# Separate step tables for turns, result copies, row casts and additions, and 13 casts of h on VectorE instead of 6

## The edit

Five tables that were formulas are written out, and the set of steps in which VectorE makes the cast of h is another. Nothing else differs: the same instructions run, but seven casts of 128x512 go from ScalarE's queue to VectorE's, and the side jobs stand behind other steps.

```diff
-        DVE_HIGH, DVE_HIGHS_FROM = 0, 6
+        DVE_HIGHS = {23, 26, 29, 30, 32, 34, 37, 39, 40, 41, 42, 43, 46}
...
-        XE_TURN_AT = {HCH * m - 5: m for m in SPARSE_UNITS}
-        XE_HIGH_AT = {n + 2: m for n, m in XE_TURN_AT.items()}
-        XE_LOW_AT = {n + 3: m for n, m in XE_TURN_AT.items()}
-        COPY_OUT_AT = {HCH * (m + 1) + 2: m for m in range(UNITS - 1)}
-        TURN_AT = {max(KEPT_AT - 2 + 2 * m, HCH * (m + 1)): m for m in range(UNITS - 1)}
-        COMBINE_AT = {min(n + 3, STEPS - 1): m for n, m in TURN_AT.items()}
+        XE_TURN_AT = {15: 5, 18: 6, 22: 7, 26: 8}
+        XE_HIGH_AT = {17: 5, 21: 6, 25: 7, 29: 8}
+        XE_LOW_AT = {17: 5, 21: 6, 24: 7, 29: 8}
+        COPY_OUT_AT = {12: 1, 15: 2, 17: 3, 23: 4, 28: 5, 31: 6, 34: 7, 37: 8, 42: 9, 46: 10}
+        TURN_AT = {12: 0, 15: 1, 16: 2, 18: 3, 21: 4, 27: 5, 30: 6, 32: 7, 36: 8, 42: 9, 45: 10}
+        COMBINE_AT = {15: 0, 16: 1, 18: 2, 20: 3, 26: 4, 30: 5, 33: 6, 35: 7, 37: 8, 44: 9, 47: 10}
...
         def by_dve(n):
-            return n % HCH == DVE_HIGH and n >= HCH * DVE_HIGHS_FROM
+            return n in DVE_HIGHS
```

## The computation

```python
x = x + xattn(layernorm(x), ctx)              # x: 2 x 512 tokens, 128 channels
xt = layernorm(x).reshape(1024, 128)
gates = softmax(xt @ Wg)                      # 8 experts
idx1, idx2 = best and second best expert of each token
w1, w2 = gate1 / (gate1 + gate2 + 1e-9), gate2 / (gate1 + gate2 + 1e-9)
xe[idx, pos] = xt                             # capacity 512 slots per expert
h  = gelu(xe @ W1 + b1, approximate=False)    # 128 -> 512
ye = h @ W2 + b2                              # 512 -> 128
out = ye[idx1, pos1] * w1 * keep1 + ye[idx2, pos2] * w2 * keep2
x = x + out
```

## Baseline

| what | value |
|---|---|
| median of 3 runs | 149.08 us (148.94 to 149.40) |
| profiled execution, its own time | 149.56 us |
| its span in the trace | 147.8 us |
| busy in the span: PE / DVE / ACT / POOL | 125.6 / 105.9 / 90.3 / 94.6 us |
| 104 to 112 us: PE / DVE / ACT busy | 6.81 / 4.65 / 5.39 us of 8.00 |
| 128 to 136 us: PE / DVE / ACT busy | 8.00 / 5.81 / 6.20 us of 8.00 |
| cast of h on ScalarE (L632) | 42, mean 598 ns |

### Its profile

The page is one execution under the profiler, slowest core; times in us unless marked ns, Lnnn a source line. Parts: engine busy times, 40 slices in busy tenths (PEclk is TensorE's granted clock), DMA queues, the critical chain, the costliest instruction groups (busy, mean ns, idle before and its releaser), DMA issues.

```text
span 147.8 us, 2961 instructions
## 1 busy us (share of the span) xinstructions
PE 125.6 (85%) x1053; PEld 95.7 (65%) x1053; DVE 105.9 (72%) x228; ACT 90.3 (61%) x170; POOL 94.6 (64%) x138
## 2 busy tenths in 40 slices
PE   6786689859999989999999887969696999999930
PEld 2345457647878767877678666758484877878710
DVE  1478986969999559548998938476564857749573
ACT  4254525143335397589959667575849688797950
POOL 8739999986778767740017777789755465572360
PEclk9999999999999999999999999999999999999997
DMA  4894004453413331051001323462001000001822
GB/s 115 256 345 150 0 7 118 131 144 92 106 42 107 95 95 48 18 155 27 0 0 36 53 39 52 58 40 13 0 18 32 18 17 23 9 8 30 251 71 74
DMA packets 15789, 10.69 MB, mean 72 GB/s; under 512 B 1456, under 2 KB 14384, under 8 KB 15776
## 3 DMA queue, kind: packets, MB, share of 16 engines
q1 hardware_dynamic: 14464, 8.67, 20.2%
q0 software_dynamic: 1024, 1.49, 6.8%
q10 hardware_dynamic: 288, 0.37, 1.0%
HBM read 7.39 MB, written 3.74 MB: 75 GB/s over the span
## 4 chain that ended last, share of the span: by engine, by line
PE 31%; POOL 19%; DVE 19%; issue 11%; ACT 6%; DMA 3%; POOLq 0%; DVEq 0%; ACTq 0%; SPq 0%
PE score L1054 5%; POOL w_lo L482 4%; PE score L1056 4%; PE score L1055 4%; PE bank L1056 4%; PE bank L1054 4%; PE bank L1055 4%; DVE shifted L773 3%; PE bank L1293 3%; POOL shifted L556 2%; DVE h_lo L815 2%; ACT score L625 2%; POOL xrow L497 2%; POOL w_hi L479 2%; DMA shifted<-mixed_rows 2%
## 5 line engine op out<-in xcount | busy, mean ns | idle before, releaser
L815 DVE TENSOR_TENSOR h_lo<-score,h_hi 128x512 fp32r<-128x512 f32 x48 | 32.7, 687 | 22.3 <-ACT h_hi L632 22.0
L625 ACT ACTIVATE score<-score,pb 128x512 f32<-128x512 f32 x48 | 31.7, 661 | 11.4 <-PE score L1056 10.8
L611 ACT ACTIVATE probs<-bank 128x512 f32<-128x512 f32 x24 | 13.5, 596 | 23.7 <-PE bank L1125 23.7
L632 ACT ACTIVATE h_hi<-score 128x512 fp32r<-128x512 f32 x42 | 25.1, 598 | 1.3
L543 POOL DMA_INDIRECT mixed_rows<-xn,row_of x16 | 15.8, 990 | 11.8 <-DVE xn L983 8.1
L482 POOL TENSOR_TENSOR w_lo<-w_raw,w_hi 128x512 fp32r<-128x512 f32 x16 | 20.6, 1285 | 1.3
L1054 PE MATMUL bank<-h_hi,w_lo 128*128 128x512 f32 x48 | 19.3, 403 | 0.2 <-DVE h_lo L815 0.2
L1056 PE MATMUL bank<-h_hi,w_hi 128*128 128x512 f32 x48 | 18.9, 394 | 0.0
L1055 PE MATMUL bank<-h_lo,w_hi 128*128 128x512 f32 x48 | 18.8, 391 | 0.0
L523 POOL DMA_INDIRECT X<-x_rows,row_of x8 | 8.4, 1051 | 14.9 <-DVE row_of L945 12.8
L1125 PE MATMUL bank<-cst,shifted 128*128 128x128 f32 x96 | 13.5, 277 | 0.7 <-ACT probs L611 0.7
(11 more groups left out here) (165 smaller groups left out, 260.3 us busy)
## 6 DMA issues: line engine op xcount, KB each, us to landing
w_raw<-in_w SPq DMA_DIRECT2D x16, 256.0 KB, 2.9
x_rows<-xrow SPq DMA_DIRECT2D x17, 64.0 KB, 1.6
mixed_rows<-y_sb SPq DMA_DIRECT2D x4, 256.0 KB, 5.2
shifted<-mixed_rows SPq DMA_DIRECT2D x4, 256.0 KB, 3.9
X<-in_x SPq DMA_DIRECT2D x2, 256.0 KB, 4.8
mixed_rows<-xn,row_of POOLq DMA_INDIRECT x16, 2.1
out<-X SPq DMA_DIRECT2D x1, 256.0 KB, 2.3
out<-X SPq DMA_DIRECT2D x2, 128.0 KB, 1.9
```

Source lines behind the costliest of these rows:

```text
L611: nc.scalar.activation(probs[:, t % 2, j * QUAD * P:(j + 1) * QUAD * P], turned_bank[u % 2][:], ACT.Exp, scale=SCALE).then_inc(exp_done, 1)
L625: nc.scalar.activation(score[:, r, :], score[:, r, :], ACT.Gelu, bias=B("b1")[:, at:at + 1]).then_inc(gelu_done, 1)
L632: nc.scalar.activation(h_hi[:, r, :], score[:, r, :], ACT.Copy).then_inc(h_hi_done, 1)
L815: nc.vector.tensor_tensor(h_lo[:, r, :], score[:, r, :], h_hi[:, r, :].bitcast(f32), ALU.subtract).then_inc(h_done, 1)
```

## Forecast, written ahead of the run

TensorE was taken to set the pace, with the end following VectorE's copy of the last sparse unit. Gains of 3.2 + 0.7 + 0.6 = 4.5 us took 149.08 to 144.6 us, between 142.2 and 147.2.

## Timing with the edit

The edit saved 3.4% of the run time.

The changed kernel takes 144.19 us (median, 143.85 to 144.37) against 149.18 us for the kernel before beside it: a ratio of 0.9663, 95% interval 0.9639 to 0.9687. The profiled execution has a span of 142.6 us; before it was 147.8 us.

What follows compares the result with a forecast made beforehand.

Steps and rivals of the forecast that it cites:

- The step that failed: TensorE's three waits at the turns of units 4, 5 and 6 for ScalarE's result copy: all 3.2 us come back.
- The term for the low parts: TensorE's 1.4 us wait at an up for fetched rows: low parts earlier return about half, 0.7 us.
- The casts: Seven casts leave ScalarE (4.2 us) for VectorE (4.8 us); both have room, so nothing is counted.
- The end: From VectorE's copy of the last sparse unit, 20.4 us to the span's end; its earlier step gives about 0.6 us more.
- The way to the slower side: VectorE's casts and low parts hold down up, turns close to additions wait: 151 us; slower by over 0.3%, chance 0.08.

## Review

### Why the prediction was right in its time and wrong in its cause

The time: 144.6 us was forecast with a gain of 4.5 us, and 144.19 us with 4.99 us was measured. The main cause of the measured outcome is not the one that was named. It is the earlier place of the fetched rows' turn on TensorE and of their low part on VectorE. (The rows that a sparse unit works on are turned, then split into a high and a low part; only then can TensorE start the unit's first matmuls, `up`.) With these tables alone the kernel went from 149.51 to 144.69 us (ratio 0.9668, against 0.9663 for the whole change); with the table of the low part alone put back the changed kernel took 149.60 to 153.74 us in its four runs, against 149.51 for the kernel before: the gain was gone.

- **The step that failed: that TensorE's three waits, 3.2 us together, at the turns of the results of units 4, 5 and 6 (back to token rows) hang on ScalarE's copy of the result alone, and that moving these turns back returns all of it.** The copies, turns of results and additions moved alone made the kernel 5.05% slower, 157.58 us against 149.90. The waits for ScalarE's copy did go, but 9.6 us of waits at the sparse units' first `up` took their place. In the kernel before the turn of the result stood in a gap that the rows' low part held open as well: at the third sparse unit the turn ended at 105.81 us, the low part at 105.84, and `up` began at 105.94. With the 13 casts alone, which let that copy out sooner, the turn there waited 0.45 us instead of 1.05, and the `up` behind it, which had not waited, waited 0.84 us; the kernel took 149.73 us. The copy was late for the same reason as the low part: ScalarE stood idle 1.19 us for the turn of the rows. With the rows' tables alone ScalarE did not wait there, and the copy was out in time with its turn at the old step. A wait list names the instruction that stood first in the queue; the next one had the same time to wait and was not listed.
- **The term for the low parts was too small.** It was put at 0.7 us, half of the one 1.4 us wait that the list did name, rightly read as the first sparse unit's wait for its low part. That wait was all won, and the same chain was behind the three 1.05 us waits at the turns too. One such wait also cost more than its 1.05 us: before, the turns at steps 20, 24 and 28 followed each other at 8.0 us (97.12, 105.15, 113.15), while with the rows' tables alone, at the same steps, they did at 6.5 us (95.88, 102.38, 108.92), so 1.5 us each.
- **The casts were counted as nothing, and that held.** Alone they gave a ratio of 1.0007 (0.9982 to 1.0032), and with them put back the changed kernel took 143.86 us. That VectorE idled 22.3 us before the low parts of h (the hidden values) in the kernel before, and 4.1 us in the changed one, bought no time.
- **The end was modelled on an instruction that no longer set it.** The prediction let the end follow VectorE's copy of the last sparse unit to rows by 20.4 us, plus 0.6 us from the copy's earlier step. With the rows' tables alone that held: the copy came 4.57 us earlier (127.45 to 122.88) and the span was 4.6 us shorter (147.8 to 143.2). With the whole change the copy came 7.04 us earlier (at 120.41, after a wait of 2.33 us for an earlier scatter to land), the span only 5.2 us. Before, GpSimd, which scatters the sparse units' rows to memory, waited for each of the four units, 8.1 us together; after, its 16 scatters run about 1.29 us apart and only the first waits. In the trace the 5.2 us are: the first scatter 0.59 us later (108.41 to 109.00), the way from the first to the last scatter 4.91 us shorter (24.35 to 19.44), the way from the last scatter to the end 0.88 us shorter (15.04 to 14.16).
- **That the sum came so close is in part luck.** It counted 3.9 us of waits won on TensorE, where the last matmul of TensorE's last `down` started 6.7 us earlier; what was missed there was partly lost again at the scatters, which the sum did not have as a limit of their own.
- **The way to the slower side** was named as VectorE overloaded by casts, and by turns close to their additions, at 151 us. The casts did nothing of the kind; the additions can cost that much, but by standing in VectorE's queue in front of the rows' low part, as the run with the copies, turns and additions moved alone shows (157.58 us).

The scatters as the limit were tested: with the first sparse unit's result copied, turned and passed to the scatters one to two steps earlier the changed kernel took 142.37 us, its first scatter 2.10 us earlier, with the last matmul of TensorE's last `down` where it was. How much each of the two earlier places (turn and low part of the rows) is worth without the other, in the kernel before, was not tried: the run with the low parts put back also had the additions in their new places.

The Trainium skill, in the page "PSUM — Partial Sum Buffer", section "Engine vs sequencer instructions", says that the queues of ScalarE, VectorE and GpSimd are strictly first in, first out. The traces agree: in the run with the low parts put back the rows' high part was ready at 102.00 us and the low part began at 105.11, right behind a 1.12 us addition that started at 104.08.

### What to carry to other kernels

Before moving an instruction that waits, look at what the next one in the same queue needs and when that is ready: if both get what they wait for at nearly the same time (here 0.03 us apart), moving the first wins nothing. A side job that feeds another engine's next unit is better placed in front of side jobs that only pass results on, as long as passing them on does not set the end, and a table of steps should be judged by the chain from producer to consumer through all queues, not by one engine's wait list. When waits on the busiest engine go, look which serial queue (here the scatters) now runs without a gap.

### What the runs showed that was not expected

With turns, copies and additions moved alone, TensorE's granted clock fell in and behind the stretch with the longest wait (stretch, its us, busy us and count of PE, PEld, DVE, ACT and POOL, granted clock, DMA share, GB/s):

```profile
96.00:104.00 8.00, 6.15 (x31) 4.82 (x30) 3.96 (x6) 4.88 (x9) 7.41 (x8) 1.00 0.42 28
104.00:112.00 8.00, 5.12 (x16) 3.72 (x16) 4.30 (x9) 4.26 (x8) 1.96 (x3) 0.79 0.00 0
112.00:120.00 8.00, 5.55 (x27) 4.28 (x26) 3.17 (x5) 4.43 (x8) 1.10 (x1) 0.93 0.00 0
120.00:128.00 8.00, 8.00 (x35) 6.35 (x34) 3.83 (x6) 5.15 (x9) 4.67 (x5) 0.86 0.10 33
```

Soon after the wait of 2.88 us that ended at 108.02, matmuls of 512 columns followed each other at 0.43 us instead of 0.23 us in the chain of waits, the lower of the two clock levels (1.2 instead of 2.4 GHz), and again after the next wait, of 2.45 us, about eight matmuls each time. At 0.20 us a matmul that is, as an estimate, some 3 us of the 7.0 us by which this run's span is longer than before (154.8 against 147.8). The length of a wait alone did not decide it: behind a wait of 2.44 us earlier in the same run (87.54 to 89.97), and behind one of 2.46 us in the changed kernel with the low parts put back, matmuls followed each other at 0.23 us.

In the changed kernel a scatter of 128 rows took 0.98 us of GpSimd's queue and a gap of 0.30 us (the first two 1.10 and 1.01 us), also where its rows had long been ready, and the last landed 2.10 us after its start. The Trainium skill, "Perfetto Trace Analysis", section "DMA Instruction — SWDGE (GPSIMD)", says that the profiled time of such an instruction is the making of descriptors and ends before the data have moved; the traces agree, with the last scatter's 0.98 us on GpSimd over 1.12 us before it landed.
